# Decoder layer on 8 cores: last three heads, attention-to-feed-forward transition and the place of one decoded chunk rearranged

### Which function is being tuned?

```python
x = x + self_attention(layernorm(x), Wq, Wk, Wv, Wo)     # 16 heads of 128, rope, causal
x = x + cross_attention(layernorm(x), ctx, Wq, bq, Wk, bk)
x = x + ffn(layernorm(x), gate_codes, gate_scales, up_codes, up_scales, down_codes, down_scales)

def cross_attention(logits, features, Wq, bq, Wk, bk):
    query = einsum('bnc,dc->bnd', features, Wq) + bq
    key = einsum('bnc,dc->bnd', features, Wk) + bk
    attention = softmax(einsum('bnd,bmd->bnm', query, key), axis=-1)
    return einsum('bln,bmn->blm', logits, attention)     # logits = layernorm(x), width 512

def ffn(x, ...):                                          # weights: 4-bit codes x scale per 32
    gate, up = x @ Wg.T, x @ Wu.T                         # 512 -> 4096
    return (gelu_tanh(gate) * up) @ Wd.T                  # 4096 -> 512
```

### Which lines change?

- Chunk 13 is loaded early into a buffer of its own and decoded in heads 2 to 6, one of its five operations per head, instead of all five after the last head. The buffer lies where the cross attention's inputs come later, so their load moves from place 9 to place 12 of the queue.
- In heads 12 to 14 the context is split before the output and feed-forward weights, at the end of the same turn of the loop, and not at the start of the next.
- The last head: exponential and normalisation are interleaved by tile; the cross normalisation is cut into three parts, the first in head 14; the first output tile stands before the second tile's context; two of the four copies of the cross matrix go to VectorE.
- The raw x1 is turned instead of x1 less its mean. The mean is put in by ScalarE, which forms (x1 - mean * rstd); the attention's rows sum to 1, so that this is the same.
- x1's moments and x2's are aggregated and rooted for both tiles at once. Of x2's two turned tiles VectorE takes the second's high part.
- weights(1, 0) moves behind the norm, weights(1, 2) and its split into the loop of the chunks, and lo_of_ffn(f + 2, 1) behind the low part of the gated values. Filler products that keep the clock up go from 14 to 18 and stand ahead of both turns.

```diff
@@ -48,7 +48,7 @@
...
-NORM_WAIT = 14
+NORM_WAIT = 18
@@ -78,14 +78,16 @@
...
-UNITS = [(0, 0), (0, 1), (0, 2), (1, 0), (1, 1), (1, 2), (2, 0), (2, 1)]
-for _chunk in range(3, NF):
+UNITS = [(0, 0), (0, 1), (0, 2), (1, 0), (1, 1)]
+for _chunk in range(2, NF):
     UNITS += [(_chunk, 0), (_chunk, 1), (_chunk - 1, 2)]
 UNITS += [(NF - 1, 2)]
 
 
 DECODED_IN_HEADS = 13
+APART = 13
 LATE_DECODED = (14, 15)
+FIRST_STEP = 2
 STEPS = 5
 
@@ -216,8 +220,8 @@
         SCORES = ((SA_BANK, slice(PA, PB)), (SB_BANK, slice(PB, P_LEN)))
         CROSS = (V_BANK, PT_BANK, V_BANK, PT_BANK)
         X_BANKS = (SA_BANK, SB_BANK, O_BANK, O_BANK + 1, PT_BANK, V_BANK, PT_BANK, V_BANK)
-        TURNED_BANKS = (K_BANK, PT_BANK, SB_BANK, PT_BANK)
-        MIX_BANKS = ((K_BANK, Q_BANK), (SB_BANK, SA_BANK))
+        TURNED_BANKS = (K_BANK, PT_BANK, SB_BANK, V_BANK)
+        MIX_BANKS = ((K_BANK, K_BANK), (SB_BANK, SA_BANK))
         HALVES = (slice(0, D // 2), slice(D // 2, D))
         QK = (slice(0, Q), slice(Q, Q + S))
@@ -299,8 +310,9 @@
                 sp.dma_start(wv_raw[:, c, :], wv_in[g, :, c, :]).then_inc(s_wv[c], 16)
 
             def ffn_codes(d):
-                needs(sp, s_dec, d - RING + 1)
-                sp.dma_start(packed[:, d % RING, :], codes_in[0, d]).then_inc(s_codes[d % RING], 16)
+                n = turn_of(d)
+                needs(sp, s_dec, n - RING + 1)
+                sp.dma_start(packed[:, n % RING, :], codes_in[0, d]).then_inc(s_codes[n % RING], 16)
 
             def ffn_scales(d):
 
@@ -310,6 +322,7 @@
                 sp.dma_start(scales_gu[:, d % 2, :], src).then_inc(s_scales_gu[d % 2], 16)
 
             def cross_inputs():
+                sp.wait_ge(s_dec_apart, 1)
                 for c in range(CC):
                     sp.dma_start(cx[:, c, :], ctx_in[:, c, :]).then_inc(s_cin[c], 16)
                     sp.dma_start(xw[:, c, :, :], xw_in[:, c, :, :]).then_inc(s_cin[c], 16)
@@ -328,16 +341,18 @@
...
             for c in range(KC):
                 value_weights(2, c)
             head_weights(3)
             head_weights(4)
             for u in range(5, PIECES):
-                ffn_codes(u - 2)
+                if u - 2 != APART:
+                    ffn_codes(u - 2)
                 head_weights(u)
                 if u - 5 < KC:
                     value_weights(3, u - 5)
-                if u == 9:
+                if u == 12:
                     cross_inputs()
...
-                pe.wait_ge(s_xn, n + 1)
+                if TT <= n < TT + QT:
+                    pe.wait_ge(s_x1, n - TT + 1)
+                else:
+                    pe.wait_ge(s_xn, n + 1 if n < TT else n + 1 - QT)
                 last_in_bank = max((m for m in range(n) if X_BANKS[m] == X_BANKS[n]), default=None)
                 if last_in_bank is not None:
                     pe.wait_ge(s_xt_hi, last_in_bank + 1)
                     if last_in_bank < TT:
                         pe.wait_ge(s_xt_lo, last_in_bank + 1)
                 dst = bank[X_BANKS[n]]
-                src = (centred(n) if n < TT else xn[:, n % 2, :]).rearrange("q (c p) -> q c p" if n < TT + QT else "q (p c) -> q c p", c=KC)
+                src = centred(n) if n < TT else x[:, n - TT, :] if n < TT + QT else xn[:, n % 2, :]
+                src = src.rearrange("q (c p) -> q c p" if n < TT + QT else "q (p c) -> q c p", c=KC)
                 for c in range(KC):
@@ -528,8 +547,6 @@
 
             def cross_transpose(c):
                 pe.wait_ge(s_cnorm, TT)
-                if TURNED_BANKS[c] in TURNED_BANKS[:c]:
-                    pe.wait_ge(s_ca, TURNED_BANKS.index(TURNED_BANKS[c]) + 1)
                 for t in range(TT):
                     last = pe.transpose(bank[TURNED_BANKS[c]][:, t * P:(t + 1) * P], xe[:, t, c * P:(c + 1) * P], ident[:, :])
                 last.then_inc(s_ct, 1)
@@ -586,44 +603,45 @@
             pe.wait_ge(s_prob, 2 * last_head + 1)
             turn(V_BANK, 0, PA)
             turn(V_BANK, P, PA + P).then_inc(s_pt, 1)
+            cross_transpose(0)
+            cross_transpose(1)
+            pe.wait_ge(s_ptc, 2 * last_head + 1)
+            for i, kb in enumerate((0, 2)):
+                last = pe.matmul(LAST_CTX[0], v[:, group, kb, head_cols], pT[:, i * P:(i + 1) * P], start=i == 0, stop=i == 1)
+            last.then_inc(s_pv, 1)
+            cross_transpose(2)
             pe.wait_ge(s_prob, 2 * last_head + 2)
             for i in range(TT):
                 last = turn(SA_BANK, i * P, PB + i * P)
             last.then_inc(s_pt, 1)
-            cross_transpose(0)
-            pe.wait_ge(s_ptc, 2 * last_head + 1)
-            for i, kb in enumerate((0, 2)):
-                last = pe.matmul(LAST_CTX[0], v[:, group, kb, head_cols], pT[:, i * P:(i + 1) * P], start=i == 0, stop=i == 1)
-            last.then_inc(s_pv, 1)
-            cross_transpose(1)
+            output_tile(last_head, 0, H)
             pe.wait_ge(s_ptc, 2 * last_head + 2)
-            pe.wait_ge(s_ca, 1)
+            pe.wait_ge(s_ca[0], 1)
             for kb in range(TT):
                 last = pe.matmul(LAST_CTX[1], v[:, group, kb, head_cols], pT[:, 2 * P + kb * P:2 * P + (kb + 1) * P],
                                  start=kb == 0, stop=kb == TT - 1)
             last.then_inc(s_pv, 1)
-            output_tile(last_head, 0, H)
-            cross_transpose(2)
-            output_tile(last_head, 1, H + 1)
             cross_transpose(3)
-
-            pe.wait_ge(s_ca, TT)
 
             def mix(t, half):
                 pe.wait_ge(s_xt_hi, TT + t + 1)
                 for c in range(KC):
+                    if (t, half) == (0, 0):
+                        pe.wait_ge(s_ca[c // 2], c % 2 + 1)
                     last = pe.matmul(bank[MIX_BANKS[t][half]][:, HALVES[half]], xT_cross[:, c, t * P:(t + 1) * P],
                                      turned_matrix[:, half, c, :], start=c == 0, stop=c == KC - 1)
                 last.then_inc(s_mix, 1)
 
+            pe.wait_ge(s_ca[0], 2)
             transpose_x(TT)
+            output_tile(last_head, 1, H + 1)
             mix(0, 0)
             transpose_x(TT + 1)
             mix(0, 1)
             mix(1, 0)
             mix(1, 1)
+            keep_clock(NORM_WAIT, O_BANK)
             transpose_x(TT + QT)
-            keep_clock(NORM_WAIT, O_BANK)
             transpose_x(TT + QT + 1)
 
             def gate_up(f):
@@ -662,7 +680,8 @@
                                        f == 0 and nib == 0, f == NF - 1 and nib == 1)
                     last.then_inc(s_down, 1)
 
-            pe.wait_ge(s_xt_hi, TT + 2 * QT)
+            pe.wait_ge(s_xt_hi, TT + 2 * QT - 1)
+            pe.wait_ge(s_last_hi, 1)
             for f in range(NF):
                 gate_up(f)
@@ -771,18 +789,20 @@
 
             def copy_turned(c):
                 act.wait_ge(s_ct, c + 1)
-                copy(turned_matrix[:, :, c, :], bank[TURNED_BANKS[c]][:, :].rearrange("p (a n) -> p a n", a=2), s_ca)
+                copy(turned_matrix[:, :, c, :], bank[TURNED_BANKS[c]][:, :].rearrange("p (a n) -> p a n", a=2), s_ca[1])
 
             for s in range(H - 1):
-                if s > 0:
+                if s - 1 in VALUES:
                     hi_of_context(s - 1)
                 if s == H - 3:
                     cross_copy(1)
                 if s == H - 2:
                     cross_exponentials(0)
                     cross_exponentials(1)
-                softmax(s)
-                normalise(s)
+                for i in range(2):
+                    exponentials(s, i)
...
                 if s + 2 < H:
                     hi_of_query_key_weights(s + 2)
                 if s in VALUES:
@@ -797,6 +817,7 @@
                 if s in VALUES:
                     copy_values(*VALUES[s])
                 else:
+                    hi_of_context(s)
                     hi_of_output_weights(s + 2)
                     hi_of_ffn(0, FIRST_WEIGHTS.index(s))
@@ -805,29 +826,31 @@
                 needs(act, s_out, QT * (H - 2))
                 copy(c_hi[:, (H - 1) % 2, t * P:(t + 1) * P], LAST_CTX[t], s_chi)
 
-            hi_of_context(H - 2)
             cross_exponentials(2)
             hi_of_output_weights(H + 1)
             cross_exponentials(3)
-            softmax(H - 1)
-            normalise(H - 1)
+            exponentials(H - 1, 0)
+            normalise(H - 1, 0)
+            exponentials(H - 1, 1)
             act.wait_ge(s_pt, 2 * H - 1)
             copy(pT[:, 0:2 * P], bank[V_BANK][:, 0:2 * P], s_ptc)
+            normalise(H - 1, 1)
+            hi_of_last_context(0)
             act.wait_ge(s_pt, 2 * H)
             copy(pT[:, 2 * P:6 * P], bank[SA_BANK][:, :], s_ptc)
-            copy_turned(0)
-            hi_of_last_context(0)
-            copy_turned(1)
+            copy_turned(2)
             hi_of_last_context(1)
-            copy_turned(2)
-            copy_turned(3)
 
             for n in range(TT, TT + QT):
                 act.wait_ge(s_xt, n + 1)
```

(175 more changed lines are left out.)

7 lines of the change are left out of this document (5 added, 2 removed).

### What did one profiled run look like?

One profiled execution on the slowest core, in us unless ns is written; L12 is line 12 of the kernel. 1 busy time (PEld: TensorE's weight loads), 2 busy tenths in 40 slices (PEclk: granted clock), 3 DMA queues, 4 the chain that ended last, 5 costly groups with the idle time before them and its releaser, 6 DMA issues.

```text
span 367.1 us, 5997 instructions; the slowest of 8 cores (365.3 to 367.1 us)
## 1 busy us (share of the span) xinstructions
PE 351.8 (96%) x2154; PEld 309.8 (84%) x2154; DVE 312.8 (85%) x634; ACT 197.1 (54%) x345; POOL 79.2 (22%) x53
## 2 busy tenths in 40 slices
PE   7799899999999999999999888999999999999996
PEld 7678788888888888887777677989999999999994
DVE  3968978878888778789587898999999999999953
ACT  1646567665676655675776622655554444455520
POOL 0061555334554323331562200000000000000000
PEclk9899999999999999999999999999999999999999
DMA  7798323555441263312110000100001110000001
GB/s 192 252 263 200 112 87 102 85 137 127 129 132 60 100 191 111 93 56 71 50 58 0 3 0 2 59 29 30 29 30 36 45 36 30 29 30 0 2 0 57
DMA packets 13852, 28.03 MB, mean 76 GB/s; under 512 B 1664, under 2 KB 4480, under 8 KB 13824
## 3 DMA queue, kind: packets, MB, share of 16 engines
q1 hardware_dynamic: 13824, 27.66, 26.3%
HBM read 27.13 MB, written 0.52 MB: 75 GB/s over the span
## 4 chain that ended last, share of the span: by engine, by line
PE 83%; DVE 10%; ACT 2%; issue 2%; DMA 2%; SPq 0%; DVEq 0%; ACTq 0%
PE bank L399 24%; PE bank L401 23%; PE bank L400 23%; PE bank L458 2%; PE bank L501 2%; DMA x_others<-x_in 2%; PE bank L482 2%; PE bank L485 2%; PE bank L483 2%; DVE w_f L1010 1%; DVE w_lo L1016 1%; DVE ln_stats L859 1%; PE bank L516 1%; PE bank L496 1%; PE bank L506 1%
## 5 line engine op out<-in xcount | busy, mean ns | idle before, releaser
L399 PE MATMUL bank<-xT,w_hi 128*128 128x256 f32 x252 | 70.8, 281 | 0.0
L401 PE MATMUL bank<-xT,w_lo 128*128 128x256 f32 x252 | 70.8, 281 | 0.0
L400 PE MATMUL bank<-xT,w_hi 128*128 128x256 f32 x252 | 70.7, 281 | 0.0
L675 ACT ACTIVATE w_hi<-w_f 128x1024 fp32r<-128x1024 f32 x48 | 50.5, 1056 | 28.6 <-DVE w_f L1010 27.6
L365 POOL TENSOR_TENSOR wh_lo<-wqk_raw,wh_hi 128x1024 fp32r<-128x1024 f32 x15 | 36.1, 2403 | 113.4 <-ACT wh_hi L675 93.8
L1016 DVE TENSOR_TENSOR w_lo<-w_f,w_hi 128x1024 fp32r<-128x1024 f32 x45 | 53.6, 1217 | 0.3 <-ACT w_hi L675 0.3
L400 PEld LDWEIGHTS bank<-xT,w_hi 128*128 128x128 f32 x252 | 47.5, 188 | 0.5
L399 PEld LDWEIGHTS bank<-xT,w_hi 128*128 128x128 f32 x252 | 47.4, 188 | 0.5
L401 PEld LDWEIGHTS bank<-xT,w_lo 128*128 128x128 f32 x252 | 47.5, 188 | 0.0
L399 PE MATMUL bank<-xT,wh_hi 128*128 128x256 f32 (+1 forms) x128 | 44.1, 344 | 2.1 <-DVE wh_lo L904 2.1
L401 PE MATMUL bank<-xT,wh_lo 128*128 128x256 f32 (+1 forms) x128 | 43.9, 343 | 0.0
(11 more groups left out here) (129 smaller groups left out, 807.3 us busy)
## 6 DMA issues: line engine op xcount, KB each, us to landing
wqk_raw<-wqk_in SPq DMA_DIRECT2D x16, 512.0 KB, 3.3
wv_raw<-wv_in SPq DMA_DIRECT2D x16, 256.0 KB, 7.0
wo_raw<-wo_in SPq DMA_DIRECT2D x16, 256.0 KB, 4.2
scales_gu<-scales_gu_in SPq DMA_DIRECT2D x16, 256.0 KB, 3.2
packed<-codes_in SPq DMA_DIRECT2D x16, 192.0 KB, 5.1
x<-x_in SPq DMA_DIRECT2D x2, 256.0 KB, 2.8
x_others<-x_in SPq DMA_DIRECT2D x2, 256.0 KB, 5.6
rope_t<-rope_in SPq DMA_DIRECT2D x1, 512.0 KB, 11.1
```

The source lines that it names most:

```text
L399: pe.matmul(dst, hi, rhi, start=first, stop=False)
L400: pe.matmul(dst, hi, rlo, start=False, stop=False)
L401: return pe.matmul(dst, lo, rhi, start=False, stop=last)
L675: act.activation(dst, src, ACT.Copy).then_inc(done, 1)
```

### How long did it take before?

| | before |
|---|---|
| three runs, us | 387.08, 369.51, 386.5 (median 386.5) |
| the profiled execution | 369.62 us, span 367.1 us |
| spans of the eight cores | 365.3 to 367.1 us |
| TensorE busy | 351.8 us (96%) |
| VectorE busy | 312.8 us (85%) |
| ScalarE busy | 197.1 us (54%) |
| GpSimd busy | 79.2 us (22%) |
| granted TensorE clock of the cores | 0.994 to 1.000 |

### Did it help?

Run time stayed within half a per cent, up by 0.37%.

| | before | after |
|---|---|---|
| median, us | 369.54 | 370.92 |
| ratio after / before, 95% interval | | 1.0037 (1.0025 to 1.0050) |
| span of the slowest core, us | 367.1 | 369.0 |
| TensorE busy, us | 351.8 | 355.4 |
| VectorE busy, us | 312.8 | 316.0 |

The medians are of five executions each. The change made the kernel 0.4% slower; 366.3 us had been predicted. Two of the five executions of the kernel before took 386.5 and 387.08 us, and the chip that ran the first four experiments granted most cores a lower clock in the feed-forward, in the kernel before too, so each time is compared only with the kernel before on the same chip, and stages with stages at the same granted clock.

What follows compares the result with a forecast made beforehand. The prediction took the feed-forward as bound by TensorE (123.66 us busy of 123.70), VectorE close behind, with gains only from idle TensorE time ahead of it: 369.6 - 1.2 - 3.0 + 0.9 = 366.3 us, range 363.3 to 369.8.

Steps and rivals of the forecast that it cites:

- Heads: Last heads: with contexts split ahead of weights, TensorE's 0.57 and 0.56 us waits before the last two score products go, about 1.2 us.
- Chunk 13's decoding and part of the normalisation: Heads: five decoding steps and half of the cross normalisation fit into VectorE's gaps, at no cost.
- Transition: Between attention and feed-forward: the chain loses 4.8 us and gains about 0.9 twice, net 3.0 us saved.
- 4.8 us lost from the chain: Transition: 0.6 of cross normalisation, two mean subtractions of 0.49, the 1.23 weight product and a second root of about 2.0.
- 1.8 given back: Transition: a ScalarE pass with its handoffs, about 0.9 us, and a wait for the mixing products, about 0.9.
- the sum had 1.58: Transition, up to the first root: 0.6 us of cross normalisation and two mean subtractions of 0.49 go.
- the second root: Transition, between moments and norm: one of two second roots goes, read as about 2.0 us.
- Feed-forward: Feed-forward stage: postponed product and earlier start put VectorE about a microsecond further behind TensorE, about 0.9 us of new waits.
- The prediction's way to end slower: VectorE's debt unrepaid over ten chunks, 0.2 to 0.3 us each, early heads delayed as much: 5 us more, about 371 us.

Runs made afterwards that it cites:

- the first four experiments: Changed kernel with GpSimd held back, 381.03 us; fillers, 383.39; one weight product back, 385.06; kernel before with contexts ahead of weights, 386.81; kernel before there, 385.5.

### Why was the prediction wrong?

366.3 us was predicted, in a range of 363.3 to 369.8, and 370.92 us was measured: slower than the 369.54 of the kernel before, where a gain was forecast.

**The main cause: VectorE and GpSimd shut each other out, and the change put VectorE's instructions where GpSimd's subtractions run.** The change moves contexts ahead of weights on ScalarE, so GpSimd's subtraction of the feed-forward weights starts later, and it moves part of the cross normalisation into the heads and ahead of the last head's masks. In the changed kernel a weight product of 1.22 us then took 2.49 us and a normalised tile of about 0.5 us took 2.03 us, both ending just behind a GpSimd subtraction. With only GpSimd's two subtractions held back until VectorE had normalised, all work unchanged, the rows went back to 1.22 and 0.49 us, the last two score products moved from 11.47 to 10.33 us apart, and the way (from the last head's score product to the feed-forward's first product) fell from 26.87 to 23.93 us: 1.1 and 2.9 us, of the 4.6 by which the forecast was off. That kernel took 381.03 us against 385.5 of the kernel before on the same chip (ratio 0.9883). The Trainium skill, page "SBUF — State Buffer", section "Who interferes with whom", says that VectorE and GpSimd share a port pair held exclusively for an instruction, for a VectorE instruction in a 2-port mode or, against a GpSimd instruction that reads SBUF, one with two SBUF inputs. The trace agrees: the product reads two SBUF tensors, the normalisation is a float32 tensor_scalar from SBUF to SBUF, and a mask, which reads one operand from PSUM, took its usual 0.69 us at 190.91, in the midst of a GpSimd subtraction (190.51 to 192.93).

Step by step:

- *Heads: two waits of about 0.57 us go, 1.2 us won.* The first distance between score products fell from 11.47 to 10.38 us, more than its wait. The second rose from 11.16 to 11.47 us, since the long product and two normalised tiles now stand ahead of VectorE's work on the next keys; with GpSimd held back it is 10.33 us. So 0.8 us were won of some 1.9.
- *Chunk 13's decoding and part of the normalisation go into VectorE's gaps at no cost.* Right for the decoding: the heads that hold it stay about 11.26 us apart. **This is the step that failed**, for the normalisation and for the weight product beside it: a gap of VectorE was taken for free time without a look at GpSimd, a term of nothing that cost 1.1 us in the heads and 2.9 us on the way.
- *Transition: 4.8 us lost from the chain, 1.8 given back, net -3.0 us.* Measured +1.2 us (26.87 against 25.70); with GpSimd held back the way takes 23.93 us, 1.8 less than before. The 2.9 us between 26.87 and 23.93 have two parts. The wait for GpSimd itself is 1.3 us (25.22 to 23.93). The rest, 1.4 to 1.7 us by core, is TensorE's clock: it fell to 1.2 GHz behind 2.69 us of idle time, and the turns and contexts just behind are on the path. With fillers in the gap, and on a core that kept its clock without them, the way took 25.2 us although VectorE's long row was there.
- *Among the 4.8 us, 1.23 for the weight product that moves behind the norm.* It is worth nothing: with GpSimd held back the way is 23.93 us with the product in its old place and in its new one. VectorE waits for ScalarE's pass and for the mixing products anyway (0.79 and 0.52 us without the product there, 0.00 and 0.23 with it). That accounts for the 1.2 us between the 1.8 won and the 3.0 forecast, but the other terms agree in sum only, which is luck: up to the first root 0.45 us are won where the sum had 1.58, since VectorE waits there for TensorE; and the second root, now of both tiles, takes 2.15 us instead of 1.72, with both tiles' norms behind it, so that from its end to the first product it takes 2.66 us instead of 2.04, for which the sum had nothing. The waits, 0.23 us with the product in its old place instead of the 1.8 counted, made up for most of this.
- *ScalarE's queue was left out.* The context was put ahead of two copies of weights, and these copies now run late, just before and behind the last score product, with the last exponentials behind them. In the kernel before with this part alone, the first turn of the last head's probabilities starts 4.45 us after the score product and not 3.42, the clock falls, VectorE and GpSimd meet, and 1.7 us won in the heads become 1.3 us lost (386.81 against 385.5 us). In the changed kernel with GpSimd held back this turn starts 4.10 us after the score product.
- *Feed-forward: 0.9 us of new TensorE waits.* Mechanism and size held: from the first product to the start of the last chunk's down products 132.61 against 131.48 us, 1.1 more. With one weight product alone put back ahead of the norm the stage takes 131.3 us at full clock, and the way to it no longer. The waits hide in a TensorE that looks 100% busy: seven of its chunks take 8.6 to 8.7 us instead of 8.45, five with the product put back and two in the kernel before. 8.70 us is VectorE's own period, as the starts of its g_lo (low part of the gated values) show (273.34, 282.05, 290.75); a VectorE that enters the stage with more to do is caught up sooner.

The prediction's way to end slower was this debt, unpaid, with the decoding slowing the early heads. The debt cost 1.1 us, not 5, and the early heads did not move. That it named about 371 us, and 370.92 was measured, is chance.

VectorE in the changed kernel's feed-forward, two of its turns, with hardly a gap:

```profile
273.34 0.69 DVE L1213 TENSOR_TENSOR g_lo<-gated,g_hi 128x512 fp32r<-128x512 f32 x1
...
282.05 0.69 DVE L1213 TENSOR_TENSOR g_lo<-gated,g_hi 128x512 fp32r<-128x512 f32 x1
282.65 1.22 DVE L1051 TENSOR_TENSOR w_lo<-w_f,w_hi 128x1024 fp32r<-128x1024 f32 x1
283.79 2.36 DVE L1045 SCALAR_TENSOR_TENSOR w_f<-value,scales_gu 128x1024 f32<-128x1024 fp8e4 x2
...
290.75 0.69 DVE L1213 TENSOR_TENSOR g_lo<-gated,g_hi 128x512 fp32r<-128x512 f32 x1
```

With both repairs, GpSimd held back and the product returned, the kernel takes 365.32 us against 369.83 on one chip (ratio 0.9873), and the changed kernel 370.97 there. That the 365.32 us are near the forecast is partly luck: the forecast had the product in its other place, 0.7 us too little for the heads and 1.2 us too much for the transition. What stays open is why 2.7 us of idle time lowered the clock on 23 of the 24 cores traced with it and not on one.

### What carries over to other kernels?

A gap in VectorE's timeline is free for an instruction that reads two SBUF tensors, or for a float32 tensor_scalar between SBUF tensors, only where GpSimd's timeline is empty too; before moving one, lay both side by side, and if they meet, delay the engine that nobody waits for. When an instruction is moved ahead in a queue, list what it overtook and who waits for that next: here the gain of one head was handed back in the next. And where two engines are within a few per cent of each other, a stage's busy share no longer tells which one sets its pace; compare the period of each per chunk.

### What did the runs show of the hardware?

A wait for the shared access is not shown as idle time: the waiting VectorE instruction simply has a longer row (2.03 and 2.49 us, against 0.49 and 1.22 us), and counts as busy. One wait of 2.7 us on TensorE cost 1.4 to 1.7 us more behind it (2.7 us on one core), through a clock at 1.2 GHz; 11 filler products (2.6 us) in the gap were enough to avoid that. Waits of 1.08 us in the same place did no harm, while behind waits of 1.41 and 0.76 us, in the kernel before with the contexts alone ahead, the clock fell to 0.60 and 0.55 in two stretches of 2 us.
